# Splitting the attention output product into high and low halves, with the lists of all engines ordered anew

## The chip, the cores and the metric

The kernel runs on one core of a Trainium2 chip. The metric is the device time of one execution in microseconds (us). A core has a matrix engine (TensorE, "PE" in the profile, with its weight loads as "PEld"), VectorE ("DVE"), ScalarE ("ACT"), GpSimd ("POOL") and SyncE ("SP"), which issues DMAs. Each engine works through its own list in order; semaphores order the lists among each other.

## What is computed

Tokens `x` of shape (128, 32, 256) pass through two blocks. With `cond` a weight plus a low-rank adapter that a per-batch index picks:

```python
x = x + attn(cond(x, ..., itok_B_0_3), W_qkv, W_out)
x = x + ffn(cond2(x, ..., itok_B_0_6), w_gate_up, w_down)

# attn, per channel (no softmax), along the 32 positions of a sequence:
q, k = elu(q) + 1, elu(k) + 1
out = q * cumsum(k * v) / (q * cumsum(k) + 1e-9)
return out @ W_out.T * 16 ** (-0.5)        # the "output product"
# ffn: 8-bit quantisation of x, h and both weights, silu(gate) * up, down product
```

## The kernel before

The 4096 tokens are cut into 8 chunks of 512 (`CH`); NCH is 8. Of each chunk the channels stand on the 128 partitions in two halves (`KD` = 2), k = 0 and 1; h = 0 and 1 are the halves of its tokens. Every engine has a list of small jobs that is written out by hand: `start_up()` (chunks 0 to 3 enter), `step(n, b)`, run for n = 4 and 5, and `finish()` (chunks 6 and 7 and what is left). In a step the engines work on four chunks at once: `c[0]` is projected to q, k and v, `c[1]` gets its output product and second condition, `c[2]` its gate and up products, `c[3]` its down product.

The jobs around the change, in the order of a chunk:

- POOL `product` makes `den` = q·ksum and `num` = q·kvsum (128x512 each, for k = 0 and 1). ACT `first_inverse` makes a first reciprocal `rcp` with Ln and Exp, DVE `newton_factor` and `newton` refine it, and POOL `ratio` (line 1493) multiplies `rcp` and `num` into `attn`.
- PE `out_job(n, h)` waits for both halves of `attn`, and makes four matmuls of 256 columns in full float32, with `WoT` as weights, into the one bank that all tail jobs share. DVE `x1_full` (line 1901) adds x; the next tail job waits for that read.
- ACT `x1_high` rounds to `fp32r` (the high half), POOL `x1_low` (line 1497) makes the low half as a difference, and PE works on these with `mm3`: high·high, low·high and high·low, three matmuls in `fp32r`. The q, k, v products and the second condition (`xa_job`, `y_job`) have that form already. In `y_job` a small full-float32 product (`B2`) follows.
- PE `gate_up(m, j)` and `down(m, j)` are bf16 products of the feed-forward block; DVE `gu_scale` reads the first out of PSUM and frees its banks for the next `gate_up`, ACT `silu` follows.
- ACT needs one function table for Ln and Exp and another for Silu; `preload_act_table_set` changes it, four times in a step.
- PE `keep_busy(8)` and `keep_busy(5)` are matmuls whose result nobody reads, between the last down products.

SP issues in one list the loads of x, the transposes by DMA and the stores of the result. `Wo` is transposed on PE in `start_up`, and DVE `wo_scale` scales it by -0.25 into `WoT`.

Of the kernel before, what the change touches and what calls it, by code (L numbers as in the profile page):

```python
# [14 lines left out]
P = 128  # L15
# [27 lines left out]
def adaln_attn_ffn_kernel(nc, x, itok1, itok2, W_base, Wt, A1, B1, Wp, sc1, W_qkv, W_out,  # L43
# [21 lines left out]
    with ExitStack() as ctx:  # L65
# [75 lines left out]
        WoT = sb("WoT", [P, KD, D])  # L141
# [45 lines left out]
        attn = sb("attn", [P, KD, CH])  # L187
# [49 lines left out]
        s_attn, s_x1T = sem("s_attn"), sem("s_x1T")  # L237
        s_xhi, s_zf, s_zhi = sem("s_xhi"), sem("s_zf"), sem("s_zhi")
# [91 lines left out]
        def _(sp):  # L330
# [61 lines left out]
            def start_up():  # L392

                load_x(2, 0)
                load_x(1, 1)
                w1_transpose(0)
                w1_transpose(1)
                w1_transpose(2)
                spread_scales()
                load_x(4, 0)  # L400
                y_transpose(0, 0, 0)
                load_x(3, 1)
                y_transpose(0, 0, 1)
                wd_transpose(0)
                wd_transpose(1)
                y_transpose(1, 1, 0)
                hid_transpose(0, 0)
                y_transpose(1, 1, 1)
                hid_transpose(0, 1)
                hid_transpose(0, 2)  # L410
                hid_transpose(0, 3)
                store(0, 0)
                load_x(5, 1)
                y_transpose(2, 0, 0)
                hid_transpose(1, 0)
                hid_transpose(1, 1)
                y_transpose(2, 0, 1)
                store(0, 1)
                hid_transpose(1, 2)
                store(0, 2)  # L420
                hid_transpose(1, 3)
                store(1, 0)
                y_transpose(3, 1, 0)
                store(0, 3)
                hid_transpose(2, 0)
                hid_transpose(2, 1)
                load_x(6, 0)
                store(1, 2)
                store(1, 3)
                store(1, 1)  # L430
                y_transpose(3, 1, 1)
                hid_transpose(2, 3)
                hid_transpose(2, 2)
                hid_transpose(3, 0)
                y_transpose(4, 0, 0)
                hid_transpose(3, 1)
                load_x(7, 1)
                y_transpose(4, 0, 1)
                store(2, 2)
                store(2, 0)  # L440
                hid_transpose(3, 2)
                store(2, 1)
# [3 lines left out]
                store(3, 3)  # L446
                hid_transpose(4, 0)
                y_transpose(5, 1, 1)
                store(3, 0)
                hid_transpose(4, 1)  # L450
                store(3, 1)
                store(3, 2)
                hid_transpose(4, 2)
                store(4, 0)
                store(4, 1)
                hid_transpose(4, 3)
                y_transpose(6, 0, 0)
                hid_transpose(5, 0)
                hid_transpose(5, 1)
                y_transpose(6, 0, 1)  # L460
                store(4, 3)
                hid_transpose(5, 2)
                store(5, 0)
                hid_transpose(5, 3)
                store(4, 2)
                y_transpose(7, 1, 0)
                y_transpose(7, 1, 1)
                store(5, 2)
                store(5, 3)
                store(6, 0)  # L470
                store(5, 1)
                store(6, 1)
                store(6, 2)
                store(6, 3)
# [11 lines left out]
        def _(pe):  # L486
# [329 lines left out]
            def start_up():  # L816
# [11 lines left out]
                z_job(0, 0)  # L828
                g_product(0)
                qkv_transposes(2)  # L830
                base_product(2)
                qkv_job(0, 0, "k0")
                qkv_job(0, 0, "q0")
                g_product(1)
                qkv_job(0, 0, "v0")
                qkv_job(0, 0, "k1")
                qkv_job(0, 0, "q1")
                qkv_job(0, 0, "v1")
                x_transposes(1, 1, 0)
                x_transposes(1, 1, 1)  # L840
                scale_transpose()
                a2_transposes()
                b2_transposes()
                wo_transposes()
                w2_transposes()
# [52 lines left out]
                qkv_job(3, 1, "q1")  # L898
                y_job(2, 0, 1)
                down(0, 3)  # L900
                qkv_job(3, 1, "v1")

            def step(n, b):
                c, p = chunks(n, b)
# [1518 lines left out]
```

## Time and profile before

| | |
|---|---|
| time, median of 3 runs | 306.17 us (306.17 to 306.56) |
| the profiled execution's own time | 306.25 us |
| its span, first to last instruction | 304.5 us |
| granted TensorE clock, mean | 0.999 |
| busy PE / DVE / ACT / POOL | 93% / 85% / 79% / 64% of the span |
| DMA queues | the main queue's packets take 29.2% of 16 engines' span |

The profile comes from one execution. A row of a timeline is: start in us, duration in us, engine, line, operation, output<-inputs, shape, count, and in brackets the idle time of the engine just before with what ended it. All matmuls are recorded under the one line of the helper `mm` (L488), so they are told apart by their operands. A full-float32 matmul leaves two records. Matmuls overlap: what one costs in a stream is the distance of two starts, and not its duration.

### The profile page before, as it was taken

Reading aid. Unit: us, or ns where it says so; the run is one execution under the profiler, and the core shown is the slowest. Engines: PE = TensorE matmul, PEld = TensorE weight load, DVE = VectorE, ACT = ScalarE, POOL = GpSimd, SP = SyncE. Lnnn points to the kernel's source line nnn. Section 1 sums busy time; section 2 is a strip of 40 time slices with the busy share of each in tenths; the row PEclk is TensorE's granted clock in tenths of the full one; section 3 lists DMA queues with packets and bytes.
Section 4 is the critical chain, followed back from the end, with each engine's and each line's share of the span. In section 5 each row is a group of like instructions: output and inputs, shape, how many; then the busy total and the mean of one; then the engine's idle time right before and its main releaser. Section 6 shows DMA issues by size and latency. Waiting matters only on the chain. (4 is left out here: it accounts for less than half of the span.)

```text
span 304.5 us, 4851 instructions
## 1 busy us (share of the span) xinstructions
PE 282.3 (93%) x1529; PEld 212.0 (70%) x1529; DVE 259.9 (85%) x406; ACT 241.1 (79%) x391; POOL 196.3 (64%) x185
## 2 busy tenths in 40 slices
PE   8989889899999999998999899799899999799984
PEld 4867668687677767766876678578677677478552
DVE  3497789798899979996999699967989998977996
ACT  1635774575879889999999998789889999976972
POOL 1008539957494497568748863945893997687391
PEclk9999999999999999999999999999999999999999
DMA  7955000163301134511126020631101521322222
GB/s 224 350 126 173 1 0 2 36 199 96 71 0 32 31 53 112 72 34 43 45 60 165 2 52 1 121 77 38 26 2 36 139 46 43 69 62 65 66 70 87
DMA packets 48866, 22.27 MB, mean 73 GB/s; under 512 B 36221, under 2 KB 48458, under 8 KB 48842
## 3 DMA queue, kind: packets, MB, share of 16 engines
q1 hardware_dynamic: 48762, 21.91, 29.2%
q8 instruction: 12, 0.20, 0.3%
q14 instruction: 12, 0.10, 0.1%
q10 hardware_dynamic: 80, 0.07, 0.1%
HBM read 9.84 MB, written 4.20 MB: 46 GB/s over the span
## 5 line engine op out<-in xcount | busy, mean ns | idle before, releaser
L1504 POOL TENSOR_TENSOR shared<-shared 128x704 f32<-128x704 f32 x31 | 53.0, 1723 | 20.3 <-ACT shared L1148 20.2
L1952 DVE TENSOR_TENSOR shared<-sw_b,ps_gu 128x1408 f32<-128x1408 f32 x30 | 48.4, 1612 | 4.2 <-PE ps_gu L488 2.8
L488 PE MATMUL ps_front<-xT_hi,Wc_hi 128*128 128x512 f32 x96 | 42.5, 442 | 0.8 <-DVE kphi L1861 0.8
L488 PE MATMUL ps_gu<-W1T,shared 128*128 128x512 bf16 x180 | 40.6, 362 | 2.5 <-DMA shared<-yw 1.3
L488 PE MATMUL ps_front<-xT_hi,Wc_lo 128*128 128x512 f32 x96 | 37.9, 395 | 0.0
L488 PE MATMUL ps_front<-xT_lo,Wc_hi 128*128 128x512 f32 x96 | 37.9, 394 | 0.0
L1493 POOL TENSOR_TENSOR attn<-rcp,num 128x512 f32<-128x512 f32 x16 | 23.1, 1446 | 22.9 <-DVE rcp L1894 22.7
L1486 POOL TENSOR_TENSOR num<-qphi,kvsum 128x512 f32<-128x512 f32 x16 | 24.2, 1515 | 13.7 <-DVE kvsum L1883 11.8
L1148 ACT ACTIVATE shared<-shared,ymax 128x704 f32<-128x704 f32 x32 | 28.0, 879 | 6.1 <-DVE shared L1952 5.5
L488 PE MATMUL ps_front<-attn,WoT 128*128 128x256 f32 x128 | 30.8, 383 | 1.9 <-DVE x1f L1901 1.6
L488 PEld LDWEIGHTS ps_gu<-W1T,shared 128*128 128x128 bf16 x180 | 16.2, 97 | 23.0 <-issue 4.8
L1035 ACT ACTIVATE shared<-shared,magic,hquant 128x704 f32<-128x704 f32 x30 | 28.6, 966 | 0.3
L1529 POOL TENSOR_TENSOR shared<-shared 128x256 f32<-128x256 f32 x28 | 24.1, 867 | 7.2 <-DVE shared L2033 6.9
L488 PEld LDWEIGHTS ps_front<-attn,WoT 128*128 128x128 f32 x128 | 23.5, 190 | 7.0 <-DVE x1f L1901 2.7
L488 PE MATMUL ps_dn<-WdT,shared 128*128 128x256 bf16 x180 | 24.7, 273 | 3.0 <-DMA shared<-hw 1.9
L1486 POOL TENSOR_TENSOR den<-qphi,ksum 128x512 f32<-128x512 f32 x16 | 21.7, 1356 | 5.7 <-DVE ksum L1871 5.0
L1497 POOL TENSOR_TENSOR x1T_lo<-x1f,x1T_hi 128x512 fp32r<-128x512 f32 x16 | 21.0, 1317 | 4.6 <-ACT x1T_hi L1032 4.5
L488 PE MATMUL ps_front<-W2T_hi,x1T_hi 128*128 128x256 f32 x64 | 22.1, 346 | 2.0 <-ACT shared L1035 1.0
L1970 DVE TENSOR_REDUCE hmax<-shared 128x2 f32<-128x1408 f32 x14 | 22.6, 1611 | 0.9 <-POOL shared L1504 0.8
L488 PEld LDWEIGHTS ps_dn<-WdT,shared 128*128 128x128 bf16 x180 | 16.3, 98 | 9.6 <-DMA shared<-hw 3.1
L488 PEld LDWEIGHTS ps_front<-xT_hi,Wc_hi 128*128 128x128 f32 x96 | 18.1, 188 | 6.3 <-DVE kphi L1861 2.0
L1871 DVE TENSOR_TENSOR_SCAN ksum<-keep,kphi 128x512 f32<-128x512 f32 x16 | 21.4, 1335 | 1.1 <-ACT kphi L1116 1.1
(201 smaller groups left out, 761.1 us busy)
## 6 DMA issues: line engine op xcount, KB each, us to landing
x_in<-in_x_dram SPq DMA_DIRECT2D x8, 512.0 KB, 5.4
out_dram<-shared SPq DMA_DIRECT2D x32, 128.0 KB, 1.9
shared<-in_L_ffn_w_gate_up_dram SPq DMA_DIRECT2D x1, 1408.0 KB, 9.1
shared<-in_L_attn_W_qkv_dram SPq DMA_DIRECT2D x3, 256.0 KB, 4.9
shared<-in_L_ffn_w_down_dram SPq DMA_DIRECT2D x1, 704.0 KB, 10.1
sw_b<-scale_dram SPq DMA_DIRECT2D x1, 704.0 KB, 3.9
shared<-hw SPq DMA_TRANSPOSE x24, 2.8
shared<-in_L_cond_Wt_dram SPq DMA_DIRECT2D x1, 256.0 KB, 3.5
```

The costliest lines, as they stand in the source:

```text
L488: return nc.tensor.matmul(o, lhsT, rhs, start=start, stop=stop)
L1035: return nc.scalar.activation(o, i, ACT.Identity, bias=magic[:], scale=recip)
L1148: nc.scalar.activation(gu[:, j, 0:F], gu[:, j, 0:F], ACT.Silu, scale=ymax[b][:, j:j + 1]).then_inc(s_sil, 1)
L1486: nc.gpsimd.tensor_tensor(o[:, k, :], qphi[:, k, :], total[:, k, :], ALU.mult).then_inc(s_dn_num, 1)
L1493: nc.gpsimd.tensor_tensor(attn[:, k, :], rcp[:, k, :], num[:, k, :], ALU.mult).then_inc(s_attn, 1)
L1497: nc.gpsimd.tensor_tensor(x1T[1][:, :, half(h)], x1f[:, :, half(h)], x1T[0][:, :, half(h)].bitcast(F32), ALU.subtract).then_inc(s_x1T, 1)
L1504: nc.gpsimd.tensor_tensor(gu[:, j, F:F2], gu[:, j, F:F2], gu[:, j, 0:F], ALU.mult).then_inc(s_hid, 1)
L1529: nc.gpsimd.tensor_tensor(fin[j][:], dn_s[j % 2][:], x1k[b][:, j, :], ALU.add).then_inc(s_fin, 1)
L1871: V.tensor_tensor_scan(ksum[:, k, :], keep[:], kphi[:, k, :], 0.0, ALU.mult, ALU.add).then_inc(s_sum, 1)
L1952: V.tensor_tensor(gu[:, j, :], sw_b[:], gu_bank(m, j)[:, 0:F2], ALU.mult).then_inc(s_gu, 1)
L1970: V.tensor_reduce(hmax2[b][:, c, 0], gu[:, c, F:F2], AX_X, ALU.max, apply_absolute_value=True).then_inc(s_hstat, 1)
```

## The change

Four things change.

1. `WoT` and the ratio are kept as high and low halves. `out_job` calls `mm3`, so that it has 12 matmuls in `fp32r` where it had 4 in full float32.
2. For that, POOL `ratio` writes into `num`; a new ACT job `attn_high(n, k)` copies it to `attnT[0]`, and a new POOL job `attn_low(n, k)` writes the difference to `attnT[1]`. Both run twice for each chunk. PE waits for `attn_low` where it waited for `ratio`. The wait for the previous chunk's output product moves from `ratio` to `attn_high`, and `product(num)` waits for the last `attn_low`.
3. ACT gets `wo_high`, and DVE `wo_scale` becomes `wo_low`.
4. The lists of all five engines are in a new order, in `start_up`, `step` and `finish`. Both `keep_busy` calls stand at the end of PE's list.

```diff
-        WoT = sb("WoT", [P, KD, D])
+        WoT = halves("WoT", [P, KD, D])
-        attn = sb("attn", [P, KD, CH])
+        attnT = halves("attnT", [P, KD, CH])
...
             def out_job(n, h):
-                pe.wait_ge(s_attn, 2 * n + 2)
+                pe.wait_ge(s_attnlo, 2 * n + 2)
...
-                        last = mm(bank[:, m * HT:(m + 1) * HT], WoT[:, k, m * P:(m + 1) * P], attn[:, k, half(h)],
-                                  k == 0, k == KD - 1)
+                        last = mm3(bank[:, m * HT:(m + 1) * HT], [w[:, k, m * P:(m + 1) * P] for w in WoT],
+                                   [a[:, k, half(h)] for a in attnT], k == 0, k == KD - 1)
...
+            def wo_high():
+                high("WoT", flat_of(WoT[0]), 512, scale=-0.25)
+            def attn_high(n, k):
+                act.wait_ge(s_attn, 2 * n + k + 1)
+                wait(act, tail_ps, tail_done(n - 1, "out1"))
+                copy(attnT[0][:, k, :], num[:, k, :]).then_inc(s_attnhi, 1)
...
             def ratio(n, k):
-                wait(pool, tail_ps, tail_done(n - 1, "out1"))
-                nc.gpsimd.tensor_tensor(attn[:, k, :], rcp[:, k, :], num[:, k, :], ALU.mult).then_inc(s_attn, 1)
+                nc.gpsimd.tensor_tensor(num[:, k, :], rcp[:, k, :], num[:, k, :], ALU.mult).then_inc(s_attn, 1)
+            def attn_low(n, k):
+                pool.wait_ge(s_attnhi, 2 * n + k + 1)
+                nc.gpsimd.tensor_tensor(attnT[1][:, k, :], num[:, k, :], attnT[0][:, k, :].bitcast(F32),
+                                        ALU.subtract).then_inc(s_attnlo, 1)
```

PE's list of a step:

```diff
+                x_transposes(c[0], p[0], 0)
                 gate_up(c[2], p[2], 0)
+                x_transposes(c[0], p[0], 1)
                 down(c[3], 0)
                 x1k_job(c[2], p[2], 0)
-                x_transposes(c[0], p[0], 0)
-                x_transposes(c[0], p[0], 1)
-                down(c[3], 1)
-                x1k_job(c[2], p[2], 1)
                 gate_up(c[2], p[2], 1)
                 z_job(c[0], p[0])
+                x1k_job(c[2], p[2], 1)
                 gate_up(c[2], p[2], 2)
                 qkv_job(c[0], p[0], "k0")
                 qkv_job(c[0], p[0], "q0")
                 out_job(c[1], 0)
+                gate_up(c[2], p[2], 3)
                 out_job(c[1], 1)
-                gate_up(c[2], p[2], 3)
+                down(c[3], 1)
                 qkv_job(c[0], p[0], "v0")
+                down(c[3], 2)
                 xa_job(c[1], p[1])
                 qkv_job(c[0], p[0], "k1")
                 y_job(c[1], p[1], 0)
-                down(c[3], 2)
+                down(c[3], 3)
                 qkv_job(c[0], p[0], "q1")
-                down(c[3], 3)
                 y_job(c[1], p[1], 1)
                 qkv_job(c[0], p[0], "v1")
```

The first half of ACT's list of a step (in the second half `hid_whole(c[3], 2)`, `exp_of(c[0], p[0], "q0")` and `hid_factor(c[2], 0)` change places):

```diff
+                exp_of(c[1], p[1], "q1")
+                hid_quantise(c[3], 1)
                 hid_whole(c[3], 0)
-                hid_quantise(c[3], 1)
-                exp_of(c[1], p[1], "q1")
                 hid_whole(c[3], 1)
                 y_quantise(c[2], p[2], 1)
-                hid_factor(c[3], 1)
-                hid_quantise(c[3], 2)
-                x1k_copy(c[2], p[2], 0)
                 x_high(c[0], p[0], 0)
                 x_high(c[0], p[0], 1)
                 first_inverse(c[1], 1)
+                x1k_copy(c[2], p[2], 0)
+                hid_factor(c[3], 1)
                 nc.scalar.preload_act_table_set("silu_and_others")
                 silu(c[2], p[2], 0)
+                hid_quantise(c[3], 2)
+                hid_quantise(c[3], 3)
+                z_high(c[0])
+                attn_high(c[1], 0)
                 x1k_copy(c[2], p[2], 1)
-                z_high(c[0])
+                attn_high(c[1], 1)
                 silu(c[2], p[2], 1)
```

In DVE's list of a step `newton_factor(c[1], 1)` goes ahead of `gu_scale(c[2], 1)` and `newton(c[1], 1)` ahead of `z_mask`. In POOL's, `ratio(c[0], 0)` goes ahead of `product(c[0], 1, num)`, and `attn_low(c[0], 0)`, `attn_low(c[0], 1)` stand ahead of `hidden(c[1], 0)`. SP's `load_x(4, 0)`, `spread_scales()` and many stores change places.

In `finish` the last chunk's jobs on PE:

```diff
                 gate_up(NCH - 2, 0, 0)
+                down(NCH - 3, 0)
                 x1k_job(NCH - 2, 0, 0)
-                down(NCH - 3, 0)
-                gate_up(NCH - 2, 0, 1)
                 x1k_job(NCH - 2, 0, 1)
                 down(NCH - 3, 1)
+                gate_up(NCH - 2, 0, 1)
                 out_job(NCH - 1, 0)
                 gate_up(NCH - 2, 0, 2)
                 out_job(NCH - 1, 1)
...
-                keep_busy(8)
                 down(NCH - 2, 3)
                 hid_transposes(NCH - 1, 0)
-                keep_busy(5)
                 hid_transposes(NCH - 1, 1)
...
                 down(NCH - 1, 3)
+                keep_busy(5)
+                keep_busy(8)
```

## Rows read from the trace of the kernel before

**Rows 1.** Busy time by stretch; columns PE, PEld, DVE, ACT, POOL, granted clock, DMA.

```profile
0.00:98.00 98.00, 91.25 (x439) 69.80 (x440) 77.92 (x128) 60.34 (x108) 53.83 (x59) 1.00 0.36 101
...
131.50:165.00 33.50, 32.07 (x173) 24.20 (x172) 29.50 (x43) 31.27 (x50) 23.10 (x21) 1.00 0.29 70
...
198.50:232.00 33.50, 32.01 (x165) 25.00 (x164) 28.36 (x40) 30.42 (x46) 22.81 (x18) 1.00 0.16 35
232.00:265.50 33.50, 31.18 (x170) 22.26 (x169) 31.91 (x46) 32.39 (x51) 26.01 (x22) 1.00 0.30 68
265.50:304.50 39.00, 32.56 (x239) 23.20 (x237) 32.37 (x63) 27.05 (x43) 23.70 (x26) 1.00 0.25 68
```

**Rows 2.** The chain that ended last, two pieces of the finish on PE.

```profile
243.27 3.78 PE ps_front L488 x16
...
252.94 4.14 PE ps_front L488 x24
```

**Rows 3.** Timeline of VectorE over one step, from one x1f to the next.

```profile
140.38 0.69 DVE L1901 TENSOR_TENSOR x1f<-ps_front,xTf 128x512 f32<-128x512 f32 x1 [2.77 <-PE ps_front L488]
...
162.05 1.60 DVE L1952 TENSOR_TENSOR shared<-sw_b,ps_gu 128x1408 f32<-128x1408 f32 x1
...
165.19 1.62 DVE L1952 TENSOR_TENSOR shared<-sw_b,ps_gu 128x1408 f32<-128x1408 f32 x1 [0.30 <-PE ps_gu L488]
...
173.88 0.69 DVE L1901 TENSOR_TENSOR x1f<-ps_front,xTf 128x512 f32<-128x512 f32 x1 [2.77 <-PE ps_front L488]
```

**Rows 4.** Timeline of PE, one output job and the job behind it.

```profile
213.47 1.89 PE L488 MATMUL ps_front<-attn,WoT 128*128 128x256 f32 x8
215.19 1.35 PE L488 MATMUL ps_gu<-W1T,shared 128*128 128x512 bf16 x6
```

**Rows 5.** Timeline of PE, fp32r matmuls of 256 columns in y_job.

```profile
149.58 0.28 PE L488 MATMUL ps_front<-W2T_hi,x1T_lo 128*128 128x256 f32 x1
149.70 0.28 PE L488 MATMUL ps_front<-W2T_lo,x1T_hi 128*128 128x256 f32 x1
```

**Rows 6.** Groups by line: copy, difference, hid_max and newton_factor; busy, mean ns | idle before.

```profile
L1032 ACT ACTIVATE x1T_hi<-x1f 128x512 fp32r<-128x512 f32 x16 | 10.0, 625 | 6.8 <-DVE x1f L1901 6.8
L1497 POOL TENSOR_TENSOR x1T_lo<-x1f,x1T_hi 128x512 fp32r<-128x512 f32 x16 | 21.0, 1317 | 4.6 <-ACT x1T_hi L1032 4.5
...
L1970 DVE TENSOR_REDUCE hmax<-shared 128x2 f32<-128x1408 f32 x14 | 22.6, 1611 | 0.9 <-POOL shared L1504 0.8
...
L1889 DVE SCALAR_TENSOR_TENSOR lnd<-den,rcp 128x512 f32<-128x512 f32 x16 | 12.0, 754 | 0.1
```

**Rows 7.** Timeline of PE, the second output job of a step.

```profile
174.63 1.99 PE L488 MATMUL ps_front<-attn,WoT 128*128 128x256 f32 x8 [0.78 <-DVE x1f L1901]
```

**Rows 8.** Timeline of ScalarE in the step, from silu to k's Exp.

```profile
171.15 0.89 ACT L1148 ACTIVATE shared<-shared,ymax 128x704 f32<-128x704 f32 x1
...
173.97 0.63 ACT L1112 ACTIVATE kphi<-kphi 128x512 f32<-128x512 f32 x1
```

**Rows 9.** Timelines of POOL and PE at the first output job.

```profile
45.64 1.28 POOL L1493 TENSOR_TENSOR attn<-rcp,num 128x512 f32<-128x512 f32 x1
...
47.09 1.89 PE L488 MATMUL ps_front<-attn,WoT 128*128 128x256 f32 x8
```

**Rows 10.** Timelines of POOL and PE at the last chunk's output job.

```profile
266.15 1.28 POOL L1493 TENSOR_TENSOR attn<-rcp,num 128x512 f32<-128x512 f32 x1 [1.79 <-DVE rcp L1894]
...
267.63 1.99 PE L488 MATMUL ps_front<-attn,WoT 128*128 128x256 f32 x8
```

**Rows 11.** Timelines of DVE and POOL where a scan and a difference meet.

```profile
51.14 2.23 DVE L1871 TENSOR_TENSOR_SCAN ksum<-keep,kphi 128x512 f32<-128x512 f32 x1
...
50.62 1.66 POOL L1497 TENSOR_TENSOR x1T_lo<-x1f,x1T_hi 128x512 fp32r<-128x512 f32 x1 [0.48 <-ACT x1T_hi L1032]
```

**Rows 12.** Timeline of PE at the end: a keep_busy call, and the last down product.

```profile
292.35 1.04 PE L488 MATMUL ps_gu<-WdT 128*128 128x256 bf16 x8
...
300.24 0.83 PE L488 MATMUL ps_gu<-WdT,shared 128*128 128x256 bf16 x6 [0.51 <-DVE shared L2033]
```

More of the change, by code:

```diff
@@ L1819, in b2_copy, with wo_low @@
                 evacuate("B2", B2[:], D)
-            def wo_scale():
-                dve.wait_ge(prep_ps, PREP_DONE["WoT"])
-                V.tensor_scalar(flat_of(WoT), prep_bank("WoT"), -0.25, None, ALU.mult).then_inc(prep_sb, 1)
+            def wo_low():
+                low("WoT", flats(WoT), 512, scale=-0.25).then_inc(prep_sb, 1)
             def w2_low():
@@ L2116, in start_up @@
                 k_times_v(2, 0, 0)
-                newton(1, 1)
                 sum_k(2, 0)
+                sum_kv(2, 0)
                 gu_scale(0, 0)
+                elu_k(2, 0, 1)
                 y_whole(0, 1)
-                sum_kv(2, 0)
                 gu_scale(0, 1)
-                elu_k(2, 0, 1)
+                elu_q(2, 0, 1)
                 x1_full(1, 1, 0)
@@ L2139, in start_up @@
                 hid_recip(0, 0)
+                sum_kv(2, 1)
+                y_whole(1, 0)
+                z_mask(3, 1)
                 hid_max(0, 0, 1)
+                y_max(1, 1)
+                z_low(3)
+                y_floor(1, 1, 1)
                 hid_floor(0, 0, 1)
-                z_mask(3, 1)
-                y_whole(1, 0)
-                sum_kv(2, 1)
-                z_low(3)
-                y_max(1, 1)
+                y_recip(1, 1, 1)
+                newton_factor(2, 1)
@@ L2161, in start_up @@
+                k_times_v(3, 1, 0)
+                x1_full(2, 0, 0)
+                gu_scale(1, 2)
+                hq_pad()
                 x1_full(2, 0, 1)
-                hq_pad()
                 down_scale(0, 0)
-                gu_scale(1, 2)
-                za_mask(2)
-                k_times_v(3, 1, 0)
                 gu_scale(1, 3)
                 hid_max(1, 1, 0)
+                za_mask(2)
+                sum_kv(3, 0)
+                hid_floor(1, 1, 0)
+                hid_recip(1, 0)
@@ L2200, in step @@
                 x_low(c[0], p[0], 1)
+                newton_factor(c[1], 1)
                 gu_scale(c[2], 1)
+                newton(c[1], 1)
                 z_mask(c[0], p[0])
-                newton_factor(c[1], 1)
-                newton(c[1], 1)
                 z_low(c[0])
@@ L2324, in finish @@
+                elu_q(NCH - 1, 1, 1)
+                hid_max(NCH - 3, 1, 1)
+                y_whole(NCH - 2, 0)
+                k_times_v(NCH - 1, 1, 1)
+                sum_kv(NCH - 1, 1)
+                newton_factor(NCH - 1, 0)
+                y_max(NCH - 2, 1)
+                newton(NCH - 1, 0)
+                newton_factor(NCH - 1, 1)
+                y_floor(NCH - 2, 0, 1)
+                y_recip(NCH - 2, 0, 1)
+                down_scale(NCH - 4, 3)
                 hid_floor(NCH - 3, 1, 1)
-                y_recip(NCH - 2, 0, 1)
```

621 lines of the change are left out of this document (317 added, 304 removed).

## Prediction, made before the changed kernel was run

> **What bounds the kernel now.** I read the page first, then busy time by stretch, then the chain that ended last, then the timelines of one step. The page has PE busy for 93% of the span. By stretch, PE is the fullest engine nearly everywhere, but not far ahead: in the step from 131.5 to 165 us it has 32.07 of 33.5 us, ScalarE 31.27 and VectorE 29.50; in 232 to 265.5 ScalarE (32.39) and VectorE (31.91) are ahead of PE (31.18) [rows 1]. So there are three nearly full engines, and the reader should expect work taken from one to come up against the next. In the finish the chain runs through PE for long pieces: 3.78 and 4.14 us without a break are two of them [rows 2]. There a shorter PE job is a shorter chain.
>
> In the steps it is otherwise. Every step lasts 33.50 us (173.88 - 140.38), and two arcs close it [rows 3]. From x1_full at 140.38 VectorE works through its list, with 0.4 us of idle time at most, and reaches the next gu_scale at 162.05: 21.67 us. From there it takes 11.83 us: the next gu_scale ends 4.7 us later, gate_up, k0, q0 and the output job follow on PE, and x1_full waits 2.77 us for the last of these. PE counts in a step only within that second arc.
>
> **The change part by part.** *The output product.* A job of before starts at 213.47 and the next at 215.19: 1.72 us [rows 4]. For the new form there are rows of the same shape and order of operands: in y_job fp32r matmuls of 256 columns start 0.12 us apart (149.58, 149.70) [rows 5]. Twelve take 12 x 0.12 = 1.43 us. It saves 0.29 us per job; 16 jobs make 4.6 us of PE time. Weights change with every matmul in these rows too, so the loads are in that distance.
>
> The Trainium skill, page "FP8 and Floating Point Precision", section "TensorE Precision Notes", has full float32 as four passes through the array. By it the exchange would be 16 passes against 12, a quarter less, 0.43 us of the 1.72; the rows' 0.29 us is less than that, and I go by the rows.
>
> *High half.* 16 copies of 128x512 on ScalarE. The copy x1T_hi, of the same kind, takes 625 ns [rows 6]; starts of neighbouring copies lie closer, so 16 x 0.55 to 0.63 = 8.8 to 10.0 us more for ScalarE, 1.1 to 1.25 us per chunk. In start_up it hides: ScalarE is busy for 60.34 of 98 us. In a step it does not hide for certain: ScalarE has 33.5 - 31.27 = 2.2 us idle [rows 1], in waits of 0.2 to 0.5 us each. Two copies leave some 1.1 us of that.
>
> *Low half.* 16 differences on POOL at 1.32 us, as x1T_lo [rows 6]: 21 us. POOL has 10.4 us idle in the step [rows 1], so the time itself is covered. wo_high is one copy more (0.6 us) in start_up, under the same cover; wo_low takes wo_scale's place, at nothing.
>
> *The longer way from ratio to the product.* Each output job now waits for ratio, copy and difference. That is 0.63 + 1.32 us, with two hand-overs about 2.1 us more behind the second ratio. Where was it late before? At chunk 0 the second ratio ends at 46.92 and PE starts at 47.09 [rows 9]: no slack. The new list puts w2_transposes (0.5 us) ahead of the job and newton(0, 1) nearer, so I charge 1.4 us of the 2.1. At chunk 7 the ratio ends at 267.43 and the job starts at 267.63 [rows 10]: no slack either, but between sum_kv(7, 1) and the end of newton(7, 1) the new DVE list has no hid_max (1.61 us [rows 6]) and no gu_scale (1.62 us [rows 3]) any more, which more than pays for it. I charge nothing, with 2.1 us as the upper end.
>
> *The steps.* Second arc: newton_factor (0.75 us [rows 6]) now stands ahead of gu_scale(1), and the 0.30 us wait [rows 3] goes: +0.4. The first output job is 0.3 shorter, first arc 0 to 0.4 shorter. That would make 33.2 us. But elu_k behind x1_full needs the Exp of k0, and ScalarE gets there from silu(2) without a pause: silu at 171.15, then a table load and the two functions, the second from 173.97 to 174.60, against x1_full's end at 174.57 [rows 3, 8]. silu(2) waits for gu_scale(2), which is 0.4 later too. So the first arc starts 0.3 us later just as PE is 0.3 us earlier, and I take 33.5 us again, 0 for the two steps. Ends: -0.3 us and +0.7 us per step, the latter if both copies stand in ScalarE's way. The 0.78 us that PE waited between its two output jobs [rows 7] is filled by gate_up(3), but it is not on the arcs: nothing comes of it.
>
> *The finish.* Six output jobs (chunks 5, 6, 7) lie where the chain is PE's or, for chunk 5, where PE is the fullest engine (32.01 of 33.5 us [rows 1]): 6 x 0.29 = 1.7 us off. *start_up:* four jobs (chunks 0 and 1) save 1.2 us, and 1.4 us of waiting comes back: +0.2. The other jobs lie in the stretch and steps costed at 0.
>
> *SP's list.* load_x(4, 0) goes behind three transposes, and spread_scales ahead of the weight transposes. Both are needed a good 10 us later than they can be issued, so 0; up to +2 us if the scales, which ScalarE now copies only ahead of x1_high(0, 1), hold up the first gu_scale.
>
> *keep_busy.* Its 8 matmuls at 292.35 and the 5 later ones stood in gaps of PE; at the end of the list they take some 1.7 us from about 301.1, when only the last VectorE work and the store are left until 304.5 [rows 12]: hidden. Without them PE's gap ahead of 293.7 is 1.4 us. The granted clock was 1.00 in all stretches [rows 1], and the trace has no row at the lower level that shows its price. By bounds: nothing, or the end's down products and transposes at half speed, some 1.3 us of them on the chain.
>
> *Sum*, against the profiled execution's own 306.25 us (span 304.5 and 1.75 around it; the median is 306.17, 0.08 less): +0.2 + 0 - 1.7 = -1.5, which gives 304.7 us.
>
> **A rule that speaks against the change.** A scan on VectorE that takes 1.2 us elsewhere took 2.23 us at 51.14, while POOL's difference ran from 50.62 to 52.28: it lasted until 53.37, one scan behind the end of the difference [rows 11]. 16 more differences are 16 more such chances. In a step attn_low would meet z_low and the scans, at up to 1 us. The Trainium skill, page "SBUF — State Buffer", section "SBUF: two separate sides", calls the port pair that VectorE and GpSimd share an exclusive lock for the whole instruction, the later one blocked. By that rule, which this row bears out, each meeting would cost VectorE up to a whole difference, 1.3 us; this is part of the third rival.
>
> **The rivals.** *All of it arrives* (0.17). If the new order also removes what closes the steps, PE's 4.6 us come off: 301.6 us. For it: PE is the fullest engine over the span. Against it: a step is closed by other engines too [rows 3, 8]. *Nothing arrives* (0.14): the waits for the low half at chunks 0 and 7 (1.4 and 2.1 us) cost all of it, 306.2 us. The change not doing what it says is of this kind: distances of 0.14 us and more would make twelve matmuls as dear as before, and no row has them. *ScalarE and VectorE become the bound* (0.22), the slower side. Place: from 98 to 265.5 us, where ScalarE has about 2 us idle per 33.5. It gets 1.1 us per chunk, and VectorE up to 1 us by meetings with attn_low. It decides as soon as the waits between engines that are left add to more than 1.1 us per step: then each of some five rounds grows by about 0.8 us, +4.0, and the finish saves only 0.8 of its 1.7: 309.4 us. *The clock falls at the end* (0.07): 304.7 + 1.3 = 306.0 us.
>
> **How the numbers follow.** The forecast case, 304.7 us, has 0.40, with a range of its own from 303.3 to 305.9. What a measurement of this kernel can tell from no change is about 0.2%, 0.6 us: below 305.6 is faster, above 306.8 slower. Faster: 0.17 and 0.36 of the forecast = 0.53. Slower: 0.22 and 0.04 of the others = 0.26. Same: 0.21. The range reaches from a little under the case in which all arrives (301.0) to the end of ScalarE's case (309.5).
>
> **What would show it.** Output jobs of about 1.43 us from start to start, x12 records with attnT and WoT; ScalarE 8.8 to 10 us busier, POOL 21 us; the x1f rows of the steps 33.5 us apart (33.2 if I was too careful, 34.2 if ScalarE binds); PE's idle time "<-POOL attnT_lo" at chunks 0 and 7; scans of 2 us beside attn_low; the granted clock from 292 us on. The forecast is wrong if the time between x1f rows moves by over 0.4 us, or if start_up is longer or shorter by more than 1.5 us through its new order, which I could not cost job by job.

## The result, and the profile after

The changed kernel takes 313.81 us (median; 312.36 to 314.76), the kernel before beside it 306.17 us: a ratio of 1.0249, 95% interval 1.0202 to 1.0295. It is slower by 2.5%, where 304.7 us was forecast. The profiled execution has a time of its own of 314.76 us and a span of 312.9 us, 8.4 us more than before.

The page's first line for the changed kernel: busy time, share of the span, instructions.

```profile
PE 281.6 (90%) x1593; PEld 212.6 (68%) x1593; DVE 264.4 (85%) x406; ACT 249.8 (80%) x408; POOL 223.3 (71%) x201
```

ScalarE has 8.7 us more than before, as foreseen. GpSimd has 27 us more: 20.5 us are the differences, forecast at 21, and the rest is spread over operations that it had before. PE has 0.7 us less, where 4.6 us less were forecast. In the groups by line the new operations are what the prediction took them for ([rows 6] has their likenesses):

```profile
L1033 ACT ACTIVATE attnT_hi<-num 128x512 fp32r<-128x512 f32 x16 | 9.6, 620 | 0.0
L1521 POOL TENSOR_TENSOR attnT_lo<-num,attnT_hi 128x512 fp32r<-128x512 f32 x16 | 20.5, 1300 | 2.7 <-ACT attnT_hi L1033 2.7
```

An output job in the timeline of PE, its first matmul and the job behind it (against [rows 4]):

```profile
176.13 0.36 PE L489 MATMUL ps_front<-attnT_hi,WoT_hi 128*128 128x256 f32 x1
...
177.60 1.36 PE L489 MATMUL ps_gu<-W1T,shared 128*128 128x512 bf16 x6
```

From start to start 1.47 us, where it was 1.72; over 16 jobs that is 4.0 us. About 3 of them are eaten up by stretches at a lower clock (the last rows of this section). So every new operation has its forecast price. Nor did the steps get longer. VectorE's timeline over one of them, from x1f to x1f (against [rows 3]):

```profile
144.15 0.69 DVE L1943 TENSOR_TENSOR x1f<-ps_front,xTf 128x512 f32<-128x512 f32 x1 [2.58 <-PE ps_front L489]
...
166.02 1.61 DVE L1994 TENSOR_TENSOR shared<-sw_b,ps_gu 128x1408 f32<-128x1408 f32 x1
...
177.79 0.69 DVE L1943 TENSOR_TENSOR x1f<-ps_front,xTf 128x512 f32<-128x512 f32 x1 [2.59 <-PE ps_front L489]
```

That is 33.64 us in two arcs of 21.87 and 11.77, against 33.50 = 21.67 + 11.83. The loss lies on either side of the steps. The table has the start of the first x1f row of some chunks, each out of the timeline of VectorE; "lists alone" is an experiment below, the product of before on the new lists.

| | chunk 0 | chunk 2 | chunk 4 | chunk 6 | chunk 7 | end |
|---|---|---|---|---|---|---|
| before | 49.18 | 104.05 | 173.88 | 242.47 | 269.67 | 304.5 |
| after | 50.35 | 109.92 | 177.79 | 245.96 | 276.39 | 312.9 |
| lists alone | 49.57 | 109.41 | 177.41 | 245.94 | 279.35 | 315.2 |

Up to chunk 2 the changed kernel loses 5.9 us, by chunk 4 it has taken 2.0 of them back, then it roughly holds its distance up to chunk 6 (3.5 us), and in the finish it loses 3.2 and 1.7 us more.

*At chunk 2* the rows are VectorE's newton and x1_full, before and after, each from its own timeline:

```profile
98.25 1.29 DVE L1894 SCALAR_TENSOR_TENSOR rcp<-lnd,rcp 128x512 f32<-128x512 f32 x2
...
104.05 0.69 DVE L1901 TENSOR_TENSOR x1f<-ps_front,xTf 128x512 f32<-128x512 f32 x1 [0.28 <-PE ps_front L488]
```

```profile
101.22 1.27 DVE L1936 SCALAR_TENSOR_TENSOR rcp<-lnd,rcp 128x512 f32<-128x512 f32 x2
...
109.92 0.68 DVE L1943 TENSOR_TENSOR x1f<-ps_front,xTf 128x512 f32<-128x512 f32 x1
```

From the start of newton to x1f it was 5.80 us and is 8.70. That is 2.9 of the 3.4 us that are lost between chunk 1 (x1f at 79.03 and 81.54) and chunk 2. The row after has no idle time in brackets: VectorE isn't waiting for the product there, other jobs stand ahead of x1_full in its new list, among them a second gu_scale (1.61 us) that came behind x1_full before.

*At chunk 7* the distance of the x1f rows of chunks 6 and 7 grew from 27.20 to 30.43: 3.23 us. VectorE's second newton, GpSimd's second ratio and the differences, and PE's start, from the three timelines (against [rows 10]):

```profile
269.08 0.79 DVE L1936 SCALAR_TENSOR_TENSOR rcp<-lnd,rcp 128x512 f32<-128x512 f32 x1
...
270.42 1.27 POOL L1517 TENSOR_TENSOR num<-rcp,num 128x512 f32<-128x512 f32 x1
272.06 2.50 POOL L1521 TENSOR_TENSOR attnT_lo<-num,attnT_hi 128x512 fp32r<-128x512 f32 x2 [0.37 <-ACT attnT_hi L1033]
...
274.70 0.36 PE L489 MATMUL ps_front<-attnT_hi,WoT_hi 128*128 128x256 f32 x1 [0.19 <-POOL attnT_lo L1521]
```

The second newton ends at 269.87 and PE starts at 274.70, 4.83 us later, where it was 1.56 us before (266.07 to 267.63). That looks like the longer way through copy and difference, but it isn't: PE waited only 0.19 us for the low half. With the product of before and the new lists in finish alone (an experiment below), there is neither copy nor difference, and the way is nearly as long:

```profile
270.34 0.79 DVE L1894 SCALAR_TENSOR_TENSOR rcp<-lnd,rcp 128x512 f32<-128x512 f32 x1
...
275.61 1.89 PE L488 MATMUL ps_front<-attn,WoT 128*128 128x256 f32 x8
```

From 271.13 to 275.61 that is 4.48 us, and the distance of the x1f rows is 31.43. PE comes late to the output job because of what stands ahead of it in its list. Between the two x1f rows PE is idle for 5.7 us where it was 2.2. The longest wait, 2.01 us, is that of gate_up for the transposed `yw` (a row below); it was 0.78 us before, and is 2.05 us in the lists-alone trace.

Lastly the clock. PE's two waits of 2 us, from its timeline:

```profile
37.21 0.47 PE L489 MATMUL ps_front<-xT_hi,ZW_hi 128*128 128x512 f32 x1 [1.99 <-DVE xT_lo L1885]
...
266.44 2.26 PE L489 MATMUL ps_gu<-W1T,shared 128*128 128x512 bf16 x6 [2.01 <-DMA shared<-yw]
```

and PE alone by stretches of 2 us: length, busy, granted clock, DMA share, GB/s.

```profile
38.00:40.00 2.00, 2.00 (x6) 0.52 0.02 4
40.00:42.00 2.00, 2.00 (x7) 0.63 0.00 0
264.00:266.00 2.00, 0.43 (x3) 1.00 0.75 146
266.00:268.00 2.00, 1.56 (x5) 0.69 0.00 0
268.00:270.00 2.00, 1.65 (x8) 0.50 0.50 98
```

Behind each wait PE ran at the lower level, 1.2 GHz, for some 3 to 4 us. Before, the clock was at 1.00 in every stretch [rows 1]. The work that PE did not do at the lower clock, busy time times what is missing to 1.00, is 1.7 us in the first place and 1.3 us in the second.

### The profile page after: what moved, and what is told of

It reads as the page before. It is cut to its first block and busy times, and to the rows that moved or that the text cites. A ratio compares the mean times of both kernels' runs of the same rounds, so it can differ in the third digit from the quotient of the medians.

```text
span 312.9 us, 5041 instructions
## 1 busy us (share of the span) xinstructions
PE 281.6 (90%) x1593; PEld 212.6 (68%) x1593; DVE 264.4 (85%) x406; ACT 249.8 (80%) x408; POOL 223.3 (71%) x201
## 5 line engine op out<-in xcount | busy, mean ns | idle before, releaser
L1533 POOL TENSOR_TENSOR shared<-shared 128x704 f32<-128x704 f32 x31 | 55.5, 1806 | 12.1 <-ACT shared L1157 12.1
L489 PE MATMUL ps_gu<-W1T,shared 128*128 128x512 bf16 x180 | 41.6, 368 | 7.6 <-DVE shared L1994 3.8
L1517 POOL TENSOR_TENSOR num<-rcp,num 128x512 f32<-128x512 f32 x16 | 22.7, 1423 | 19.2 <-DVE rcp L1936 19.2
L1558 POOL TENSOR_TENSOR shared<-shared 128x256 f32<-128x256 f32 x28 | 25.3, 913 | 8.2 <-DVE shared L2075 5.9
L1512 POOL TENSOR_TENSOR num<-qphi,kvsum 128x512 f32<-128x512 f32 x16 | 21.4, 1339 | 7.0 <-DVE kvsum L1925 7.0
L1512 POOL TENSOR_TENSOR den<-qphi,ksum 128x512 f32<-128x512 f32 x16 | 25.2, 1577 | 1.4 <-DVE ksum L1913 1.2
L1486 POOL TENSOR_SCALAR shared<-shared,wrecip 128x256 f32<-128x256 f32 (+1 forms) x13 | 8.8, 687 | 23.7 <-DVE wrecip L1825 23.7
L1913 DVE TENSOR_TENSOR_SCAN ksum<-keep,kphi 128x512 f32<-128x512 f32 x16 | 22.7, 1418 | 0.0
L1521 POOL TENSOR_TENSOR attnT_lo<-num,attnT_hi 128x512 fp32r<-128x512 f32 x16 | 20.5, 1300 | 2.7 <-ACT attnT_hi L1033 2.7
```

Source lines behind the costliest of these rows:

```text
L489: return nc.tensor.matmul(o, lhsT, rhs, start=start, stop=stop)
L1512: nc.gpsimd.tensor_tensor(o[:, k, :], qphi[:, k, :], total[:, k, :], ALU.mult).then_inc(s_dn_num, 1)
L1517: nc.gpsimd.tensor_tensor(num[:, k, :], rcp[:, k, :], num[:, k, :], ALU.mult).then_inc(s_attn, 1)
L1521: nc.gpsimd.tensor_tensor(attnT[1][:, k, :], num[:, k, :], attnT[0][:, k, :].bitcast(F32), ALU.subtract).then_inc(s_attnlo, 1)
L1533: nc.gpsimd.tensor_tensor(gu[:, j, F:F2], gu[:, j, F:F2], gu[:, j, 0:F], ALU.mult).then_inc(s_hid, 1)
L1558: nc.gpsimd.tensor_tensor(fin[j][:], dn_s[j % 2][:], x1k[b][:, j, :], ALU.add).then_inc(s_fin, 1)
```

## The experiments

Each ran beside the kernel before on the same chip, which took 305.3 to 305.8 us there; the ratios are against those runs.

**Product and order apart.** First the new product on the lists of before, with each new job put in at the next place that its inputs allow. In GpSimd's step, for one:

```diff
 ratio(c[0], 0)
 ratio(c[0], 1)
+attn_low(c[0], 0)
 residual(c[2], p[2], 0)
+attn_low(c[0], 1)
 hidden(c[1], 0)
```

> The new output product, its copies and its differences, on the lists of the kernel before: each new job is put in at the nearest place that its inputs allow, nothing else moves. If the new order of the lists costs the time (my theory), the step period stays at 33.5 us and the run ends near what I predicted for the whole change, 303 to 307 us. If the product is the cause (the longer way from ratio to product, 9 us more on ScalarE, 21 us more on GpSimd), it is as slow as the changed kernel, 311 to 315 us, with PE waiting for the low half at more than chunk 0.

Measured: 326.36 us (325.19 to 329.25), ratio 1.0657 (1.0613 to 1.0702). Worse than either theory. PE's longest wait is for the low half:

```profile
PE ps_front L489 <- POOL attnT_lo L1521: 15.3, 7, 3.2
```

Then the reverse, the product of before on the new lists:

```diff
-attn_high(c[1], 0)
-attn_high(c[1], 1)
-attn_low(c[0], 0)
-attn_low(c[0], 1)
...
-wo_low()
+wo_scale()
```

> The product of the kernel before on the changed kernel's lists, less the copies and differences; keep_busy stands at the end of PE's list. If the new order costs the time: 310 to 315 us, with x1f of chunk 2 at about 109 us and of chunk 7 at about 276 us, as in the changed kernel. If the product costs it: 302 to 306.5 us, with x1f of chunk 2 near 104 us.

Measured: 315.47 us (314.16 to 316.97), ratio 1.0316 (1.0275 to 1.0356).

| | lists of before | new lists |
|---|---|---|
| product of before | 306.17 us | 315.47 us |
| new product | 326.36 us | 313.81 us |

Order and product can't be priced one by one. The new lists cost 9 us where the product doesn't need them, and save 12.5 us where it does. The lists alone, without any of the new operations, already cost as much as the whole change. That b_order_only has x1f of chunk 2 at 109.41 (table above) shows that the loss in start_up is the order's and not a wait for the new product. In the finish it has 33.41 us from chunk 6 to 7; part of that is the clock, at 0.50 from 268 to 278 us in its trace.

**PE's time.** The twelve matmuls alone: GpSimd writes the ratio at once in the high half's form.

```diff
-nc.gpsimd.tensor_tensor(attn[:, k, :], rcp[:, k, :], num[:, k, :], ALU.mult).then_inc(s_attn, 1)
+nc.gpsimd.tensor_tensor(attnT[0][:, k, :], rcp[:, k, :], num[:, k, :], ALU.mult).then_inc(s_attn, 1)
...
-last = mm(bank[:, m * HT:(m + 1) * HT], WoT[:, k, m * P:(m + 1) * P], attn[:, k, half(h)],
+last = mm3(bank[:, m * HT:(m + 1) * HT], [w[:, k, m * P:(m + 1) * P] for w in WoT],
+           [attnT[0][:, k, half(h)]] * 2, k == 0, k == KD - 1)
```

> The kernel before with the twelve matmuls alone: GpSimd writes the ratio at once in the high half's form, which is read in the low half's place too; no copies of the ratio, no differences, the lists as before (wo_high is the one new copy). The low half is left out. By the term of my prediction 16 jobs of 1.72 us become 1.43 us: 4.6 us of PE time, of which 1.5 to 4.6 us arrive, 301 to 304.5 us. Rival (steps and finish are closed by other engines, nothing arrives): 305 to 306.5 us.

Measured: 306.37 us (304.61 to 307.93), ratio 1.0029 (1.0000 to 1.0058). Nothing arrives. Then eight matmuls in place of twelve:

> As the run with the twelve matmuls alone (ratio written at once in the high half's form, no copies, no differences, lists as before), but the 4 matmuls per job for the low half are left out too: 8 matmuls a job, 16 x 0.48 = 7.7 us less PE time. Theory (PE's time is hardly on the path: steps and finish are closed by VectorE and ScalarE): 303.5 to 306 us. Rival (PE's time counts, and the twelve lost their gain to the fall of the clock at 58 us): 298 to 302 us.

Measured: 306.43 us (305.09 to 307.95), ratio 1.0029 (1.0006 to 1.0053). The first line of its page:

```profile
PE 272.9 (90%) x1529; PEld 204.1 (67%) x1529; DVE 261.1 (86%) x406; ACT 240.7 (79%) x392; POOL 196.0 (64%) x185
```

PE is 9.4 us less busy than before, and the time is the same. It isn't all dead: by the x1f rows the way from chunk 6 to 7 is 0.8 us shorter (26.41 against 27.20). But from chunk 0 to 1 it is 1.6 us longer (31.49 against 29.85), and in the twelve-matmul kernel 1.7 us longer. In the twelve-matmul kernel PE waits three times between 55 and 58 us, 1.70 us in all, where it was twice and 1.14 us. Behind these waits, PE alone by stretches:

```profile
56.00:58.00 2.00, 0.73 (x5) 1.00 0.65 128
58.00:60.00 2.00, 1.98 (x5) 0.54 0.05 7
60.00:62.00 2.00, 2.00 (x7) 0.61 0.00 0
```

At 0.54 and 0.61 PE does 1.7 us less work in these 4 us than at full clock. That the shorter jobs bring about this fall, by coming to the waits earlier, is my reading. But the fall isn't what hides a gain: of the ten runs with eight matmuls, five had a mean clock of 0.999 or 1.000, and these took 305.09 to 306.63 us, 305.50 in the median, against 305.30 for the kernel before beside them. The other five, at 0.991 to 0.994, took 306.67 us in the median.

**Copies and differences.** New product on the lists of before, without the 16 differences:

> New product on the lists of before, without the 16 differences: the high half of the ratio is read in the low half's place, so 12 matmuls and 16 copies stay, what falls away is the low half and the wait for it. Theory (the longer way from ratio to product is the cost, PE waited 15.3 us in 7 times for the low half): 309 to 314 us, step period near 34. Rival (the cost is the load of copies on ScalarE or of something else in the product): 320 us or more. If the 12 matmuls alone bring what I predicted and a copy is hidden, it ends even at 303 to 306 us.

Measured: 308.92 us (308.22 to 309.11), ratio 1.0132 (1.0095 to 1.0169), the granted clock 1.00 throughout. Against the twelve matmuls alone (1.0029) the 16 copies, and PE's wait for them, cost 1.0%, some 3 us. Against the whole product (1.0657) the differences cost 17 us. Is it the wait for them, or the work? They are issued, and PE doesn't wait for them (the edit is shown against the first experiment):

```diff
-pe.wait_ge(s_attnlo, 2 * n + 2)
+pe.wait_ge(s_attnhi, 2 * n + 2)
...
-[a[:, k, half(h)] for a in attnT], k == 0, k == KD - 1)
+[attnT[0][:, k, half(h)]] * 2, k == 0, k == KD - 1)
```

> New product on the lists of before, with all 16 copies and 16 differences issued, but the output job waits for the copies only and reads the high half in the low half's place (the low half is left out of the product). Without the differences it was 308.9 us, with the wait for them 326.4 us. Theory (the wait costs, not the work): 309 to 312 us. Rival (21 us more of GpSimd, its list being late and VectorE's scans beside it, my third rival): 316 us or more.

Measured: 325.29 us (323.00 to 326.72), ratio 1.0632 (1.0562 to 1.0702). My theory of the wait falls here: without it, it is as slow. PE now waits for something else, 10.4 us where it was 4.9 without the differences.

```profile
PE ps_front L489 <- POOL x1T_lo L1526: 10.4, 5, 2.7
```

The timeline of GpSimd shows a way to it, first of the kernel before, in a step, from the second ratio to x1_low:

```profile
168.82 1.81 POOL L1493 TENSOR_TENSOR attn<-rcp,num 128x512 f32<-128x512 f32 x1 [2.70 <-DVE rcp L1894]
170.58 0.74 POOL L1529 TENSOR_TENSOR shared<-shared 128x256 f32<-128x256 f32 x1
171.28 4.97 POOL L1504 TENSOR_TENSOR shared<-shared 128x704 f32<-128x704 f32 x3
176.20 1.28 POOL L1497 TENSOR_TENSOR x1T_lo<-x1f,x1T_hi 128x512 fp32r<-128x512 f32 x1
```

and the same stretch with the differences:

```profile
177.34 1.81 POOL L1517 TENSOR_TENSOR num<-rcp,num 128x512 f32<-128x512 f32 x1 [2.69 <-DVE rcp L1936]
179.10 1.30 POOL L1521 TENSOR_TENSOR attnT_lo<-num,attnT_hi 128x512 fp32r<-128x512 f32 x1
180.35 0.73 POOL L1558 TENSOR_TENSOR shared<-shared 128x256 f32<-128x256 f32 x1
181.04 1.30 POOL L1521 TENSOR_TENSOR attnT_lo<-num,attnT_hi 128x512 fp32r<-128x512 f32 x1
182.29 5.03 POOL L1533 TENSOR_TENSOR shared<-shared 128x704 f32<-128x704 f32 x3
187.26 2.64 POOL L1526 TENSOR_TENSOR x1T_lo<-x1f,x1T_hi 128x512 fp32r<-128x512 f32 x2
```

In both, GpSimd has not a gap between ratio and x1_low, and x1_low is what PE's xa_job waits for. From the ratio's start it was 7.38 us and is 9.92: 2.54 us, two differences, straight onto the way to x1_low. What this costs differs from chunk to chunk. By the x1f rows, u_low_unwaited loses against the run without differences 5.3 us between chunks 0 and 1, 2.6 between 4 and 5, 3.0 between 6 and 7 and 4.4 behind chunk 7, but 0.9 us or less in between. That the differences cost the 17 us is shown; that all of it goes by x1_low is not, and lost clock (a mean of 0.974 against 1.00) is part of it. GpSimd's 10.4 us of idle time per step lie elsewhere, as in the 2.70 us ahead of the ratio.

The same on the new lists:

> The changed kernel, its lists, without the 16 differences (the high half is read in the low half's place; the low half is left out). If the new lists hide the longer way, as PE's waits of 1.0 us in all for the low half say, it stays near 312 to 314 us. If GpSimd's 21 us of differences slow VectorE's scans or hold up GpSimd's own list, 307 to 311 us.

Measured: 313.09 us (311.89 to 313.72), ratio 1.0261 (1.0221 to 1.0301), no difference from the changed kernel. There the differences are hidden: this is what the new lists pay for. Its distance from chunk 6 to 7 is 31.57 us, no shorter than the changed kernel's 30.43.

**The differences on VectorE.** The same lists as in the first experiment, `attn_low` on VectorE ahead of x1_full:

```diff
+attn_low(c[1], 0)
+attn_low(c[1], 1)
 x1_full(c[1], p[1], 0)
```

> New product on the lists of before, complete, with the 16 differences made by VectorE ahead of x1_full (0.69 us each by x_low, 11 us in all) in place of GpSimd (1.31 us each). Theory (the differences cost because they hold up GpSimd's list between ratio and x1_low, and the way is 2 x 0.6 us shorter): 315 to 319 us; VectorE's first arc of 21.7 us has no slack, so up to 1.4 us per chunk comes on top of the 308.9 us without differences. If the product itself or the copies are the cause, 324 us or more.

Measured: 340.74 us (339.43 to 343.36), ratio 1.1157 (1.1107 to 1.1206), far off the 315 to 319 us that I expected. PE waits 28.1 us in 8 times for the low half. Two timelines of it, VectorE and GpSimd:

```profile
188.55 4.22 DVE L1922 TENSOR_TENSOR attnT_lo<-num,attnT_hi 128x512 fp32r<-128x512 f32 x2
```

```profile
188.43 5.88 POOL L1528 TENSOR_TENSOR shared<-shared 128x704 f32<-128x704 f32 x3
```

A difference there takes 0.68 us in the median and 2.16 at most; two beside GpSimd's `hidden` take 4.22, and `hidden` 5.88 us for three in place of 5.0. And they stand behind a gu_scale in VectorE's full list. So the run doesn't tell the place apart from the product, as it was meant to; it shows that VectorE, at this place in its list, is no way out.

**The clock.** On the lists of before, 12 idle matmuls ahead of the wait for the low half:

```diff
+if h == 0:
+    for _ in range(12):
+        mm(bank[:, 0:D], WoT[0][:, 0, 0:P], WoT[0][:, 0, :], True, True)
 pe.wait_ge(s_attnlo, 2 * n + 2)
```

> New product on the lists of before, with 12 idle matmuls of 256 columns (1.4 us of PE time, their result is overwritten) ahead of the first output job of each chunk, where PE waits for the low half. Theory (after a wait of 1.8 us or more the granted clock falls to half for some 5 us, and that is part of the 20 us): the clock stays at 1.00 in the steps and the time falls by 3 to 6 us, to 320 to 323 us. Rival (only the wait itself costs): 326 us, or up to 330 us where the idle matmuls come when the low half is there.

Measured: 323.61 us (322.29 to 324.58), ratio 1.0615 (1.0568 to 1.0663). None of its runs reaches those of the kernel without them (325.19 to 329.25). The mean clock of the profiled run rose from 0.963 to 0.999. What it did without, PE alone by stretches, behind a wait of 1.82 us:

```profile
186.00:188.00 2.00, 1.70 (x11) 0.78 0.00 0
188.00:190.00 2.00, 1.22 (x6) 0.50 0.00 0
190.00:192.00 2.00, 2.00 (x11) 0.50 0.00 0
```

So of the 20 us the clock is about 3; 17 remain with the clock held. The same in the changed kernel, 8 idle matmuls in each of its two gaps:

> The changed kernel with 8 idle matmuls of 512 columns (1.9 us of PE time, results overwritten) in each of the two gaps of 2.0 us after which the clock fell, ahead of z_job(1, 1) at 37.2 us and ahead of gate_up(NCH - 2, 0, 0) at 266.4 us. Theory (the fall of the clock carries the gap on): the clock stays at 1.00 there and 2 to 3.5 us come back, 310.5 to 312 us. Rival (what follows waits for other engines anyway): 313 to 314 us.

Measured: 312.52 us (312.04 to 315.20), ratio 1.0277 (1.0210 to 1.0343): not told apart from the changed kernel. Its edit, ahead of `z_job(1, 1)` (the other is alike, into gate_up's bank):

```diff
 head_begin(n, "z")
+if isinstance(n, int) and n == 1:
+    for _ in range(8):
+        mm(head_bank(b, "z")[:], Wc[0][:, 0, 0:P], Wc[0][:, 0, 0:512], True, True)
 pe.wait_ge(s_xT, 2 * n + 2)
```

The clock held at 38 and at 266 us, but fell at 262 instead, and the distance of chunks 6 and 7 stayed at 30.76.

Then keep_busy at its old places:

```diff
+keep_busy(8)
 down(NCH - 2, 3)
 hid_transposes(NCH - 1, 0)
+keep_busy(5)
...
-keep_busy(5)
-keep_busy(8)
```

> The changed kernel with keep_busy(8) and keep_busy(5) back at the places they have in the kernel before. If the clock that fell to 0.50 to 0.69 at 266 to 270 us and to 0.52 to 0.63 at 38 to 42 us is what costs, they come too late for both and nothing changes: 313 to 314.5 us. If the place of keep_busy matters (the rival on the clock of the end), 311 to 312.5 us.

Measured: 312.97 us (311.86 to 316.24), ratio 1.0250 (1.0189 to 1.0311). It lies between the two expectations and is not told apart from the changed kernel: no difference by the place of keep_busy shows, as charged.

**Filling the wait with work.** `out_job` issues the 8 matmuls with the high half, then waits for the low half, then issues 4:

```diff
+pe.wait_ge(s_attnhi, 2 * n + 2)
+for m in range(KD):
+    for k in range(KD):
+        for i in range(2):
+            mm(bank[:, m * HT:(m + 1) * HT], WoT[i][:, k, m * P:(m + 1) * P],
+               attnT[0][:, k, half(h)], m == 0 and k == 0 and i == 0, False)
 pe.wait_ge(s_attnlo, 2 * n + 2)
+for m in range(KD):
+    for k in range(KD):
+        last = mm(bank[:, m * HT:(m + 1) * HT], WoT[0][:, k, m * P:(m + 1) * P],
+                  attnT[1][:, k, half(h)], False, m == KD - 1 and k == KD - 1)
```

> New product on the lists of before; each output job first issues the 8 matmuls that read the high half, and waits for the low half only ahead of the last 4. Theory (the way through copy and difference is what costs): up to 0.95 us of each wait is filled with work that has to be done anyway and the clock is held, so 7 times 0.9 and some of the clock, 315 to 319 us. Rival (other waits of the step take over): 324 to 326 us.

Measured: 321.11 us (319.03 to 322.36), ratio 1.0529 (1.0466 to 1.0592), between the two expectations: 5 us of 20 come back, and PE's waits for x1T_lo rise from 1.4 to 7.5 us. In the changed kernel:

> The changed kernel, each output job issuing its 8 matmuls with the high half first and waiting for the low half only ahead of the last 4. In the new lists PE waits 1.0 us in all for the low half, and at chunk 7 the product starts 4.8 us behind the end of newton, against 1.6 us before. If that is the finish's loss, some 1 us comes back at chunk 7 and little elsewhere: 312 to 313.5 us. If the way doesn't matter in the new lists: 313.5 to 314.5 us.

Measured: 314.33 us (311.31 to 315.06), ratio 1.0271 (1.0208 to 1.0334); and with 8 idle matmuls in the first gap besides:

> The changed kernel with the high half's 8 matmuls issued ahead of the wait for the low half, and 8 idle matmuls ahead of z_job(1, 1), where PE waited 2.0 us and the clock fell to 0.52. If both help: 310 to 312 us. If the new lists are closed by other engines: 313 to 314.5 us. It stays above the kernel before in either case, since the new lists cost 9 us with the old product too.

Measured: 313.76 us (313.47 to 314.62), ratio 1.0268 (1.0245 to 1.0291). Both are the changed kernel's time. No version that I ran beats the kernel before.

**Start_up and finish.** The product of before, with the new lists in one phase only:

> The product of the kernel before, the new lists in start_up alone, less the copies and differences; steps and finish as before. By the x1f rows the new order lost 5.4 us by chunk 2 and 3.4 us by chunk 3: 309 to 312 us if it stays, 306 us if the later lists take it back.

Measured: 310.30 us (309.94 to 311.48), ratio 1.0181 (1.0143 to 1.0219). The loss stays. The mean clock was 1.00 in all four runs, so it is no matter of the clock. Its rows at chunk 2 (newton and x1_full of VectorE), with the old product:

```profile
100.60 1.27 DVE L1894 SCALAR_TENSOR_TENSOR rcp<-lnd,rcp 128x512 f32<-128x512 f32 x2
...
109.21 0.69 DVE L1901 TENSOR_TENSOR x1f<-ps_front,xTf 128x512 f32<-128x512 f32 x1
```

8.61 us, as in the changed kernel's 8.70 and not before's 5.80: the new list takes this time whether the longer way is used or not.

> The product of the kernel before, the new lists in finish alone; start_up and steps as before. With all new lists the distance of the x1f rows of chunks 6 and 7 rose from 27.2 to 33.4 us: 310 to 313 us if the finish's own order does that, 306 us if it needs what start_up and steps left late.

Measured: 314.49 us (314.08 to 314.60), ratio 1.0307 (1.0267 to 1.0347). From chunk 6 to 7 it has 31.43 us where before has 27.20: with the old product, the new order of the finish loses more there than the changed kernel does. Each alone costs; together they cost 3.2%, less than the sum, so the phases' lists depend on each other. The reverse in the changed kernel:

> The changed kernel with the finish lists of before on all engines but SP (new jobs put in, keep_busy in its old place), start_up and steps as changed. If the new finish order is a cost by itself (with the old product it cost 8.9 us): 309 to 313 us. If it is what makes room for the longer way, 317 to 322 us.

Measured: 314.98 us (314.26 to 316.67), ratio 1.0319 (1.0272 to 1.0367), hardly more than the changed kernel; neither finish is good with the new product. Here the longer way does cost: PE waits 2.43 us for the low half at chunk 7, and the distance from chunk 6 to 7 is 31.31 us. Old start_up lists in the changed kernel:

> The changed kernel with the lists of start_up of all engines as in the kernel before (new jobs put in), steps and finish as changed. By the x1f rows start_up lost about 3.8 us (chunk 3 at 144.15 against 140.38 us), so 309 to 311 us if the new order of start_up is one of two causes. If the loss in start_up comes from the product, 313 to 314.5 us.

Measured: 336.95 us, with single runs from 328.01 to 338.52, so scattered that there is no ratio. With the new product, the old start_up and the new steps don't join; the run prices nothing.

## Why the prediction was wrong

The step that failed is the price of the new order of the lists. The prediction put it at 0 in start_up and saw only a gain in the finish, -1.7 us, and summed to -1.5 us. The lists alone, with the old product, cost 3.2%, no less than the whole change with its 2.5%. By its own steps:

- *start_up* +0.2: it was +5.9 at chunk 2 and +3.9 by chunk 4. This is the step that failed first, and the prediction had named it as the one it "could not cost job by job". Alone, the new order of start_up costs 1.8%, at full clock.
- *The finish* -1.7: it was +4.9 (8.4 less the 3.5 at chunk 6). 3.2 us of it lie between chunks 6 and 7, where the new order with the old product loses 4.2; 1.7 lie behind, of which I have no account.
- *The output product*, 1.43 us a job: right, 1.47. What failed is that six of these gains were put on the path. The matmuls alone brought nothing (1.0029), nor did 9.4 us less of PE's busy time. A chain that runs through PE "for long pieces" [rows 2] tells where PE was last, not that what starts the next piece would come earlier too.
- *High half*, 8.8 to 10.0 us: right in size (9.6 us). Hidden: not on the old lists, where copies and the wait for them cost 1.0%.
- *Low half*, "the time itself is covered" by 10.4 us of idle time per step: on the new lists nothing of it shows in the time, but the reason given was not enough. On the old lists it cost 17 us, and GpSimd's stretch from ratio to x1_low is without a gap. Idle time counts only between the same two points as the added work.
- *The longer way*: charged at chunk 0 with 1.4 us, at chunk 7 with nothing. In the changed kernel PE waits for the low half twice, 0.83 us at chunk 1 and 0.19 us at chunk 7, and not at chunk 0; x1f of chunk 0 comes 1.17 us later, 0.39 with the lists alone. So nothing at chunk 7 was near, but not for the reason given: newton ended 23.9 us behind x1f of chunk 6, where it was 23.6 before, so VectorE's new list did not bring it forward. PE's own list was later still.
- *The steps*, 33.5 us: 33.64, right in the time; the two arcs moved by +0.20 and -0.06 us.
- *keep_busy*: no cost shows, as charged. The clock didn't fall at the end, where that rival looked for it, but behind two waits of 2 us.
- *SP's list* was changed together with the others in these runs. No engine's list was tried by itself, so which of them costs what stays open; the rows point at VectorE's at chunk 2 and at VectorE's and PE's in the finish.

The terms of the third rival (+4.0, and 0.9 less saved in the finish) add up to 309.6 us, and not 309.4.

Of the rivals, "nothing arrives" is right in that PE's savings don't arrive, but not in the time. The third, on the slower side, forecast 309.4 us and put the loss into the steps; the steps held, and it lies in start_up and finish.

Single rows show VectorE held up beside GpSimd. y_whole (`yw`), 0.40 us at best, took 1.49 us at 262.00, while GpSimd's product ran from 261.91 to 263.20. The Trainium skill, page "SBUF — State Buffer", section "SBUF: two separate sides", has the later of the two blocked for the whole instruction; `yw` ended 0.29 us behind the product, which agrees with it. By the page this holds for a VectorE operation with two SBUF inputs or in a mode that uses two ports; `yw` has one input, and no row shows its mode. Its 16 rows went from 7.8 to 11.6 us:

```profile
L1941 DVE TENSOR_SCALAR yw<-shared 128x512 bf16<-128x512 f32 x16 | 7.8, 486 | 1.3 <-ACT shared L1035 1.3
```

```profile
L1983 DVE TENSOR_SCALAR yw<-shared 128x512 bf16<-128x512 f32 x16 | 11.6, 724 | 0.1
```

It isn't the added differences that do this, as the third rival had it. The group has 11.7 us with the lists alone and 11.7 us on the new lists without the differences, so the new order brings these meetings. The `yw` at 262.00 is the one that gate_up waits for at 266.44, so some 1 us of that wait of 2.01 us is likely its; no run took the meeting away.

## What to carry to other kernels

In a kernel whose engines' lists are tuned against each other, don't credit time taken off the busiest engine until its waits show that something else comes earlier too; take half of that engine's job away in an experiment and see. Cost an added operation by the gap in its engine's list between its producer and the next job that others wait for, not by the engine's idle share. A new order is a change of its own: run it with the old operations before anything is credited to it, or leave its range as wide as the largest place that it moves.

## What the hardware showed

PE at half clock behind waits of 1.8 to 2.0 us was not expected in a kernel whose clock had been at 1.00 in all stretches. It isn't a matter of the wait's length alone: two other waits of the changed kernel, 1.94 us before 134.13 and 1.82 us before 167.77, left the clock at 1.00. Holding it with idle matmuls gave back 3 us of 326 where it had fallen in five places, and nothing that can be measured where it had fallen in two.
